# Scores and weights of a decoder's cross heads taken one PSUM bank at a time, with a new order of all five engines

## Chip, cores and metric

One core of one Trainium2 chip runs the whole program in one launch. The metric is the time of one execution on the device, in microseconds (us): the median of three runs before the change is 879.09 us (877.53 to 879.82).

## What is computed

Two decoder layers with a layer norm behind every residual, for 32 sequences of 128 tokens and width 128. Cut to what matters here:

```python
x = layernorm(x + mamba(x, ...))                 # norm 0
x = layernorm(x + cross_attention_1_head(x, ctx, mask, ...))   # norm 1
x = layernorm(x + expert_choice_mixture(x, ...))  # norm 2, 8 experts
x = layernorm(x + linear_attention_16_heads(x, ...))           # norm 3
x = layernorm(x + cross_heads(x, ctx, ctx, ...))  # norm 4, the "cross heads"
x = layernorm(x + top2_mixture(x, ...))           # norm 5, 6 experts

def cross_heads(query, key, value):               # 16 heads of 8 channels
    q = query @ Wq.T + bq;  k = key @ Wk.T + bk;  v = value @ Wv.T + bv
    scores = einsum('bhqd,bhkd->bhqk', q, k) / sqrt(8)
    return (softmax(scores) @ v) @ Wo.T + bo
```

## The kernel before

The 32 sequences are cut into 8 tiles of 4 sequences (512 columns), and a tile goes through both layers from end to end. Three lanes (g = 0, 1, 2) hold one tile each, so tiles 0, 3, 6 share lane 0, tiles 1, 4, 7 lane 1 and tiles 2, 5 lane 2. Every lane has its own SBUF buffers and two PSUM banks (`bank[g][0]` and `bank[g][1]`); two more banks are shared by all lanes, `bank_heads` (for the cross heads) and `bank_mamba`.

For each engine the program has a list of steps (the lists at the end of each engine's part, such as `run(pe, "pe", [...])`), and the table `TURNS` says in which order the engine takes them: each digit of an engine's string is a tile, and means the next step of that tile's list. Nothing else orders the work. Inside a step the engine waits on semaphores, so a step that isn't ready holds up all that stands behind it on that engine, of whatever tile. The letters `m` and `h` in the string of PE (TensorE) stand for a product of 128x128x512 in bf16 (line 496) that is written to `bank_mamba` or `bank_heads` and read by nobody; there are 288 of these unread products before.

Steps are named by stage: `m_` is Mamba, `c_` cross attention with one head, `f_` the expert choice mixture, `l_` linear attention, `x_` the cross heads, `e_` the last mixture.

The cross heads, for one tile:

- Queries and keys are kept to full precision as three bf16 parts each, high, middle and low. Written to DRAM and read back, they are stacked so that six products of the parts (6 x 8 channels = 48 rows) add up in one matmul. Even heads lie on partitions 0 to 47, odd heads on partitions 64 to 111. SyncE (SP) does it: `q_to_dram` writes a part once DVE or ACT has made it (line 415), `stack_q` waits for the landing and reads it back (line 445).
- First pass, `x_max` on PE (line 825): all scores of a sequence, to find each query's maximum per head. One of the 8 steps of a tile does 8 products of 128x128, taking an even and an odd head in turn, the even heads into one bank, the odd ones into the next (three banks go round, `scores_bank`). DVE reduces each bank to its maxima (`x_max` on DVE, line 975, 16 for a tile).
- The maxima, transposed on PE (`x_nmt`) and split in two parts on DVE (`x_shift`), are put under the queries as two more rows.
- Second pass, `x_weights` on PE (line 855): the same scores less the maximum, transposed, 8 steps of 8 products, even heads into bank 0, odd heads into bank 1 of the lane. ACT takes the exponential of each bank (`x_p`, line 1585). `x_values` (line 871) multiplies the weights by the values, and ACT moves the sums out (`x_sum`, line 1591).

In the second pass a step on PE waits until ACT has read both banks of the step before:

```python
else:
    pe.wait_ge(counted["x_p"][g], nth(i, g, "x_p", 2 * n - 1))
for m in range(4):
    for j in range(2):
        rows = slice(64 * j, 64 * j + SROWS)
        last = mm(bank[g][j][:, m * P:(m + 1) * P], k_set[rows, ...], q_set[rows, ...])
last.then_inc(counted["x_b"][g], 1)
```

Behind every residual, DVE takes a norm's mean and variance: the step `res` (or `c_res`, `f_res`, the last `e_acc`) adds the two halves of a tile to `R`, and then a step of its own, `norm_stats`, takes the statistics of the four sequences (line 982) and combines them (line 987).

Of the kernel before, what the change touches and what calls it, by code (L numbers as in the profile page):

```python
# [28 lines left out]
P = 128  # L29
# [82 lines left out]
           "x_a": 2 * GB, "x_amax": 4 * GB, "x_b": 2 * GB, "x_p": 4 * GB, "x_pv": 2 * GB,  # L112
# [7 lines left out]
        "0mmmmmmm000hh0h00hh02hh20hhhhhhhhhhhhhhhhh000hh0000hhh0hh010m0111010hhh01110hh0hh01hhhhhhhhhhh10hh0h01h0"  # L120
        "1111hhhhhhhhhhh0hhhhhh01000110000000010020011212010222121010hhhhhhhhhhhh0101h120hh02102hhhhh220hh021hhhh"
        "hh1hhhh2112h21212010101102100120102010100210001002m00200100100mmmm000110202m21mm10mm010012mmmm100mm01010"
        "00mm0002mm0002010120210101120212m12223123332311233221332211133113311313113121133111312133mm32213121132m3"
        "1321211231313212111mmmmmm3111mm1131231233212313223mm3233243244434223444342322334442224224244322322442222"
        "42324mmmmmm43342324223mm43424233223242424m224m2mm22232243243234423342434m3444354555453345554433454355335"
        "3533535335343355333534355mm54345343345mmm53543433453535434333mmmmmm5333mm3353454354543445354545554656665"
        "64566554466545446664466464644645644654464465546465mmmm546454456mm65445445464646m446m4mm44454465465465645"
        "564656m56665767776755776767565556755775575575775567755557567567mmmm76657565567mmm75765655675756756555mmm"
# [4 lines left out]
    "dve": (  # L133
        "00200020000020000100001000011011100110011011001000000110011111100021222211021100102201212001210111100212"
        "22221200200000000000002002021112212001100120120101112022102202012111011112011100110331111333133333332233"
        "23333311331312122321331233231222132133333133122322231222112221424222224444442444444433344443224422433233"
        "42443234343423244424442433423334433323332233253353355555553555445554555533553534344543553455435445434355"
        "55535543454454444344433444364644666666466665566566666666544554465456645545666455466466664556645556555645"
        "55445554775557777777757777766767775577575656676577567765766675657777577765676665766666655566666667777777"
        "66766776767766677777767767777777767766667777777777777777"  # L140
    ),
    "act": (
        "00000020020020000001110010111010011100100111010000000001000112201022210212021111022202001211112112121212"
        "00100100010021000001000100201022200010000110100000020002222032322333233231133231122111331132111311311121"
        "11123333121131131213133122121311111313333143433444344342244223423342442222242322432232222234442422432242"
        "23324342424222222424444254545455455453355433544335533353343335533333433455553433533534353553443435333335"
        "53555365655665666546446566455446644466544644444454454666546644456445445465466464444446466664766776777677"
        "65757556575555767755555755755566556776775655755765575775665657555557577777757776676676667676766766666766"
        "6667676767666666666666667777777777777777777776777777777777777777"
    ),  # L150
    "pool": (
        "00200020100100111101110001022220222011112011201333333222333123231444442433344243343255455554445535454453"
        "666666556564655645776777766677576765777776676777"
    ),
    "sp": (
        "01000000002001111111100111322222222222143333333333325444444444434565555555554766666666665577777777776677"
# [17 lines left out]
def decoder(nc, x, ctx_r, ctx_t, mask, w, out):  # L174
# [6 lines left out]
    with stack:  # L181
# [193 lines left out]
        def _(sp):  # L375
# [46 lines left out]
            def stacks_read(i, g):  # L422

                if number(i, g) >= SETS:
                    past, lane_ = divmod(number(i, g) - SETS, LANES)
                    sp.wait_ge(counted["x_b"][lane_], nth(past, lane_, "x_b", 2 * GB - 1))
# [58 lines left out]
        def _(pe):  # L485
# [319 lines left out]
            def x_max(n):  # L805

                b, s = n // 2, n % 2

                def step(i, g):
                    if n == 0:  # L810
# [6 lines left out]
                    if n == 5:  # L817
                        pe.wait_ge(*at(i, g, "x_nm_l0"))
                    if n >= 1:
                        pe.wait_ge(counted["x_amax"][g], nth(i, g, "x_amax", 2 * n - 1 if n == 4 else 2 * n - 2))  # L820
# [143 lines left out]
        def _(dve):  # L964
# [211 lines left out]
            def c_res(i, g):  # L1176
                dve.wait_ge(*at(i, g, "c_resid"))
                dve.wait_ge(*at(i, g, "c_rsum"))
                for b in range(GB):
                    if b % 2 == 0:  # L1180
                        dve.wait_ge(*at(i, g, f"c_out{b // 2}"))
# [610 lines left out]
```

## Time and profile before

| | |
|---|---|
| median of 3 runs | 879.09 us (877.53 to 879.82) |
| the profiled execution, its own time | 878.69 us |
| its span, from the first to the last instruction | 876.8 us |
| PE (matmul) busy | 812.2 us, 93% |
| DVE busy | 600.0 us, 68% |
| ACT busy | 458.9 us, 52% |
| POOL busy | 283.6 us, 32% |
| unread products, as the order has them | 288 |

An engine's busy time is the time in which at least one of its instructions ran. Matmuls overlap: the next one starts before the last one's result is out, so what a product costs PE is read from the starts of two that follow each other, not from its duration. Of the 288 unread products the trace has 288 weight loads and 243 products; the records of 45 products are missing. The times below are of the one profiled execution, in us from the start of its span.

### The profile page before, as it was taken

The numbers are of one execution on the slowest core, as the hardware profiler recorded it, in microseconds if no ns is written. First come the engines' busy times: TensorE is split into PE (matmuls) and PEld (weight loads), VectorE is DVE, ScalarE is ACT, GpSimd is POOL, SyncE is SP. The second block draws the span as 40 slices with busy tenths as digits, with TensorE's granted clock in tenths as the row PEclk, the third lists the DMA queues.
The fourth block names the chain that finished last, engine by engine and source line by source line (L and its number), as shares of the span: only waits on it lengthen the run. The fifth ranks groups of instructions, "written<-read, shape, count | busy, mean of one in ns | idle before, by whom it ended". The sixth has DMA issues, their size and how long they took to land.

```text
span 876.8 us, 20920 instructions
## 1 busy us (share of the span) xinstructions
PE 812.2 (93%) x8141; PEld 559.9 (64%) x8186; DVE 600.0 (68%) x2006; ACT 458.9 (52%) x856; POOL 283.6 (32%) x385
## 2 busy tenths in 40 slices
PE   5989989989999999999999999999999999899896
PEld 2447756765776667666776657665776668555545
DVE  4775588567777778687867777677866776275433
ACT  3453643654386554845376555856366553643532
POOL 2443451340435304542054404441055401430010
PEclk9999999999999999999999999999999999999999
DMA  8300023032103020042002120033000220131000
GB/s 312 125 1 14 14 60 85 4 74 77 33 5 95 16 73 3 3 121 73 2 3 86 37 73 3 15 102 80 1 3 27 73 73 3 42 72 48 3 12 13
DMA packets 24030, 42.89 MB, mean 49 GB/s; under 512 B 3182, under 2 KB 17404, under 8 KB 22140
## 3 DMA queue, kind: packets, MB, share of 16 engines
q1 hardware_dynamic: 23932, 41.55, 16.8%
q8 instruction: 65, 1.06, 0.5%
q14 instruction: 33, 0.27, 0.1%
HBM read 26.60 MB, written 14.68 MB: 47 GB/s over the span
## 4 chain that ended last, share of the span: by engine, by line
PE 64%; DVE 16%; ACT 13%; issue 5%; POOL 1%; DMA 0%; DVEq 0%; POOLq 0%; ACTq 0%
PE bank L928 8%; PE bank L943 8%; PE bank L708 6%; PE bank L727 5%; PE bank L509 4%; PE bank L504 3%; PE bank L647 3%; PE bank_heads L871 3%; ACT HF L1606 2%; PE bank L579 2%; DVE st L982 2%; PE bank L855 2%; DVE A L1052 2%; PE bank_mamba L592 2%; PE bank L605 2%
## 5 line engine op out<-in xcount | busy, mean ns | idle before, releaser
L1648 POOL TENSOR_TENSOR sm<-sm,neg_half 128x4 f32<-128x4 f32 x56 | 59.1, 1055 | 401.0 <-DVE sm L996 385.2
L1606 ACT ACTIVATE HF<-bank,w_columns 128x512 f32<-128x512 f32 x90 | 61.7, 685 | 94.7 <-PE bank L928 94.6
L928 PE MATMUL bank<-T,w_we 128*128 128x512 f32 x180 | 97.6, 624 | 10.1 <-ACT HF L1606 10.1
L943 PEld LDWEIGHTS bank<-w_we,HF 128*128 128x128 f32 x720 | 85.5, 192 | 13.0 <-issue 12.0
L943 PE MATMUL bank<-w_we,HF 128*128 128x128 f32 x720 | 89.2, 277 | 0.2 <-DVE R L1413 0.2
L1708 POOL TENSOR_SCALAR HF<-w_shapes,sm 128x128 f32<-128x128 f32 x64 | 50.7, 807 | 83.2 <-DVE sm L1245 83.2
L708 PE MATMUL bank<-A,w_w 128*128 128x128 f32 x480 | 67.9, 284 | 4.0 <-ACT HF L1541 2.7
L1413 DVE SCALAR_TENSOR_TENSOR R<-bank,sm,R 128x128 f32<-128x128 f32 x180 | 50.4, 341 | 29.9 <-PE bank L943 29.9
L975 DVE TENSOR_REDUCE sm<-bank 128x4 f32<-128x512 f32 x96 | 59.8, 641 | 15.2 <-PE bank_heads L825 8.9
L708 PEld LDWEIGHTS bank<-A,w_w 128*128 128x128 f32 x480 | 58.6, 191 | 13.3 <-ACT HF L1541 6.2
L727 PE MATMUL bank<-w_w,HT 128*32 128x128 f32 x1024 | 59.8, 273 | 0.5 <-issue 0.2
L727 PE MATMUL bank<-w_w,HF 128*32 128x128 f32 x1024 | 59.8, 274 | 0.0
L727 PEld LDWEIGHTS bank<-w_w,HT 128*32 128x32 f32 x1024 | 54.5, 110 | 5.0 <-issue 3.3
L727 PEld LDWEIGHTS bank<-w_w,HF 128*32 128x32 f32 x1024 | 54.4, 110 | 0.0
L1475 ACT ACTIVATE X<-R,sm 128x128 f32<-128x128 f32 x48 | 23.6, 492 | 43.4 <-DVE sm L1005 43.2
L1446 ACT ACTIVATE A<-bank 128x512 f32<-128x512 f32 (+1 forms) x40 | 23.9, 598 | 40.1 <-PE bank L504 23.5
L1655 POOL TENSOR_SCALAR X<-R,mv,sm 128x128 f32<-128x128 f32 x48 | 41.6, 867 | 8.5 <-POOL sm L1648 6.8
L928 PEld LDWEIGHTS bank<-T,w_we 128*128 128x128 f32 x180 | 27.2, 190 | 25.6 <-ACT HF L1606 21.8
L1687 POOL TENSOR_SCALAR PT<-w_shapes,sm 128x128 f32<-128x128 f32 x64 | 22.4, 371 | 59.6 <-DVE sm L1116 59.6
L982 DVE BATCH_NORM_STATS2 st<-R 128x6 f32<-128x128 f32 x192 | 41.4, 276 | 0.0
L496 PE MATMUL bank_mamba<-w_shapes 128*128 128x512 bf16 x137 | 39.1, 392 | 1.9 <-issue 0.9
L1585 ACT ACTIVATE PT<-bank 128x512 f32<-128x512 f32 x64 | 35.1, 595 | 7.1 <-PE bank L855 7.1
(247 smaller groups left out, 1875.6 us busy)
## 6 DMA issues: line engine op xcount, KB each, us to landing
KS<-k_parts SPq DMA_DIRECT2D x16, 384.0 KB
w_w<-in_w_w SPq DMA_DIRECT2D x2, 2048.0 KB, 12.4
k_parts<-PT SPq DMA_DIRECT2D x16, 256.0 KB, 2.4
q_parts<-HT SPq DMA_DIRECT2D x8, 384.0 KB, 2.6
QS<-q_parts SPq DMA_DIRECT2D x16, 192.0 KB
A<-in_x SPq DMA_DIRECT2D x8, 256.0 KB, 3.2
CT<-in_ctxT SPq DMA_DIRECT2D x8, 256.0 KB
A<-in_ctx SPq DMA_DIRECT2D x8, 256.0 KB, 3.7
```

What stands on the lines that cost most here:

```text
L496: mm(bank[0][k][:], dense[:, 0:P], dense, start=True, stop=True)
L708: last = mm(bank[g][choice_bank(i, g, e)][:, f * P:(f + 1) * P], wt["w1"][:, e, f * P:(f + 1) * P], A[6 + e // 4][g][:, e % 4, :], start=T ...
L727: last = mm(bank[g][1][32 * q:32 * q + 32, b * P:(b + 1) * P], hid, wt["w2"][:, 4 * half + q, f, :], start=(f == 0), stop=(f == FT0 - 1), ...
L928: mm(bank[g][up_bank(i, g, n)][:], wt["we1"][:, e, f * P:(f + 1) * P], flat(T[g]), start=True, stop=True).then_inc(counted["e_up"][g], 1)
L943: last = mm(bank[g][down_bank(i, g, e)][:, b * P:(b + 1) * P], HF[e % 2][g][:, f, b * P:(b + 1) * P], wt["we2"][:, e, f, :], start=(f == 0 ...
L975: return dve.tensor_reduce(out_, in_, AX.X, op, negate=negate)
L982: last = dve.bn_stats(st6[g][:, b, :], src[:, b, :])
L1413: last = dve.scalar_tensor_tensor(R[g][:, b, :], bank[g][down_bank(i, g, e)][:, b * P:(b + 1) * P], sm[6][g][:, b * NE1 + e:b * NE1 + e + ...
L1606: act.activation(HFW[g][:, 2 * (e % 2) + f, :], bank[g][up_bank(i, g, n)][:], ACT.Gelu, bias=col["b1"][:, n:n + 1]).then_inc(counted["e_ac ...
L1648: pool.tensor_tensor(sm[6][g][:, first:first + GB], sm[7][g][:, 0:GB], neg_half[:], ALU.pow)\
L1655: pool.tensor_scalar(X[g][:, GB - 1, :], R[g][:, GB - 1, :], mv[g][:, GB - 1, 0:1], sm[6][g][:, GB - 1:GB], ALU.subtract, ALU.mult)\
L1708: last = pool.tensor_scalar(HFW[g][:, h, b * P:(b + 1) * P], tok_row, sm[0][g][:, n:n + 1], sm[0][g][:, 8 + n:9 + n], ALU.is_equal, ALU.mult)
```

## The change

Five things are changed at once.

1. Both passes of the cross heads go bank by bank. A step of `x_max` and of `x_weights` now does the 4 products of one bank (all even or all odd heads) and there are 16 + 16 steps for a tile in place of 8 + 8. The products are the same. Each step waits for its own bank alone: in the second pass step k waits for the exponential of step k - 2, in the first pass for the maxima of step k - 3 (of k - 2 where the banks' turn shifts).
2. `norm_stats` takes the residual step into itself: first half of the residual, statistics of its two sequences, second half, statistics of the other two. DVE's lists get 6 steps shorter for a tile.
3. On SP the write of the low part of the queries now stands ahead of the first read: three writes, then the reads.
4. All strings of `TURNS` are new, for all five engines.
5. In PE's string there are 164 unread products in place of 288.

```diff
-            def x_weights(n):
-
-                b, s = n // 2, n % 2
+            def x_weights(k):
+                b, s, j = k // 4, k % 4 // 2, k % 2
...
-                    if n == 0:
-                        pe.wait_ge(counted["x_amax"][g], nth(i, g, "x_amax", 4 * GB - 2))
+                    if k < 2:
+                        pe.wait_ge(counted["x_amax"][g], nth(i, g, "x_amax", 4 * GB - 3 + k))
                     else:
-                        pe.wait_ge(counted["x_p"][g], nth(i, g, "x_p", 2 * n - 1))
+                        pe.wait_ge(counted["x_p"][g], nth(i, g, "x_p", k - 2))
                     q_set, k_set = stacks(i, g)
+                    rows = slice(64 * j, 64 * j + SROWS)
                     for m in range(4):
-                        for j in range(2):
-                            rows = slice(64 * j, 64 * j + SROWS)
-                            last = mm(bank[g][j][:, m * P:(m + 1) * P], k_set[rows, 4 * s + m, b * P:(b + 1) * P],
-                                      q_set[rows, 4 * s + m, b * P:(b + 1) * P], start=True, stop=True)
+                        last = mm(bank[g][j][:, m * P:(m + 1) * P], k_set[rows, 4 * s + m, b * P:(b + 1) * P],
+                                  q_set[rows, 4 * s + m, b * P:(b + 1) * P], start=True, stop=True)
                     last.then_inc(counted["x_b"][g], 1)
...
-            def norm_stats(n):
-                def step(i, g):
-                    stats_steps(i, g, R[g], f"n{n}", [at(i, g, f"n{n}_res{h}") for h in range(2)])\
-                        .then_inc(sig(f"n{n}_mom", g), 1)
+            def norm_stats(n, residual):
+
+                def step(i, g):
+                    for h in range(2):
+                        residual(i, g, h)
+                        dve.wait_ge(*at(i, g, f"n{n}_res{h}"))
+                        apart(dve)
+                        for b in range(2 * h, 2 * h + 2):
+                            last = dve.bn_stats(st6[g][:, b, :], R[g][:, b, :])
...
-                load_ctx_rows, k_to_dram, stack_k, q_to_dram("h"), q_to_dram("m"), stack_q("h"), q_to_dram("l"),
+                load_ctx_rows, k_to_dram, stack_k, q_to_dram("h"), q_to_dram("m"), q_to_dram("l"), stack_q("h"),
                 stack_q("m"), stack_q("l"), stack_shift(0), stack_shift(1), load_next, store,
...
-        "mmm7555mm5575675677656757mm7667776767676677667766mm66mmm76766m6676676766676mm67mm7mmmmmmmmmm6776766mmmmm"
-        "mmmmmmmmmm66mm66mm666mmmm7676767m66677676767m67677777mm77mm77mm77677mm77m777mm7mm7mmmmmmmmmmmmmmmm7mm7m7"
-        "77hhhhhhh7hhhhh77777777777777777"
+        "5576mm655756756765555mmmm5575575575557555555555555766657666775667576m76667776667666765756775666776566666"
+        "667666766666677666767656757557565676m7565566566566767777677767776777677757776777777777777777777776777757"
+        "676655757677565677577777777777777777"
```

How the instructions move is shown at three places. The first is the second pass on PE for tile 7 (lane 1), where `QS1,KS1` are the stacked queries and keys and `PT_1`, `HT_1` the weights that ACT made. Before, a step and the product with the values behind it:

```order
L855 MATMUL bank10<-QS1,KS1 128x128
L855 MATMUL bank11<-QS1,KS1 128x128
L855 MATMUL bank10<-QS1,KS1 128x128
L855 MATMUL bank11<-QS1,KS1 128x128
L855 MATMUL bank10<-QS1,KS1 128x128
L855 MATMUL bank11<-QS1,KS1 128x128
L855 MATMUL bank10<-QS1,KS1 128x128
L855 MATMUL bank11<-QS1,KS1 128x128
L871 MATMUL bank_heads<-PT_1,A47_1 32x128 x8
L496 MATMUL bank_mamba<-w_shapes 128x512
```

After (the lines have other numbers there, 852 for 855 and 868 for 871):

```order
L868 MATMUL bank_heads<-PT_1,A47_1 32x128 x8
L852 MATMUL bank10<-QS1,KS1 128x128 x4
L852 MATMUL bank11<-QS1,KS1 128x128 x4
L868 MATMUL bank_heads<-HT_1,A47_1 32x128 x8
L852 MATMUL bank10<-QS1,KS1 128x128 x4
L852 MATMUL bank11<-QS1,KS1 128x128 x4
```

Where banks 10 and 11 took turns by product, there are now four products in a row into one bank.

The second place is the end of PE's stream, from the rows of tile 7's sums (line 882, after: 879) to its gate of the last mixture (line 514). Before:

```order
L882 MATMUL bank10<-w_shapes,A03_1 128x128 x4
L882 MATMUL bank11<-w_shapes,A03_1 128x128 x4
L496 MATMUL bank_mamba<-w_shapes 128x512 x2
L504 MATMUL bank10<-w_shapes,A03_1 128x128 x4
L496 MATMUL bank_mamba<-w_shapes 128x512 x2
L647 MATMUL bank10<-w_wo1,A03_1 128x128 x2
L647 MATMUL bank11<-w_wo1,A03_1 128x128 x2
L496 MATMUL bank_mamba<-w_shapes 128x512 x16
L504 MATMUL bank11<-w_shapes,X1 128x128 x4
L496 MATMUL bank_mamba<-w_shapes 128x512 x2
L514 MATMUL bank10<-T1,w_wg 32x128 x4
```

After, where `T0`, `HF_0` belong to tile 6 and `T2`, `HF_2` to tile 5 (925 is 928 before, 940 is 943):

```order
L925 MATMUL bank20<-T2,w_we1 128x512
L504 MATMUL bank10<-w_shapes,A03_1 128x128 x4
L925 MATMUL bank00<-T0,w_we1 128x512
L647 MATMUL bank10<-w_wo1,A03_1 128x128 x2
L647 MATMUL bank11<-w_wo1,A03_1 128x128 x2
L940 MATMUL bank01<-w_we2,HF_0 128x128 x8
L925 MATMUL bank00<-T0,w_we1 128x512
L925 MATMUL bank20<-T2,w_we1 128x512
L940 MATMUL bank21<-w_we2,HF_2 128x128 x8
L504 MATMUL bank11<-w_shapes,X1 128x128 x4
L925 MATMUL bank20<-T2,w_we1 128x512
L514 MATMUL bank10<-T1,w_wg 32x128 x4
```

Unread products stood between tile 7's own steps; now the last mixtures of tiles 5 and 6 stand there.

The third place is SP's queue, the queries of tile 0. Before:

```order
L415 DMA q_parts0<-HT_0 128x3x512
L415 DMA q_parts0<-HT_0 128x2x512
L445 DMA QS0<-q_parts0 24x4096 x2
L415 DMA q_parts0<-HT_0 128x512
L445 DMA QS0<-q_parts0 16x4096 x2
L445 DMA QS0<-q_parts0 8x4096 x2
```

After:

```order
L415 DMA q_parts0<-HT_0 128x3x512
L415 DMA q_parts0<-HT_0 128x2x512
L415 DMA q_parts0<-HT_0 128x512
L445 DMA QS0<-q_parts0 24x4096 x2
L445 DMA QS0<-q_parts0 16x4096 x2
L445 DMA QS0<-q_parts0 8x4096 x2
```

The third write now goes ahead of the first read, which waits for the first write's landing.

## Rows read from the trace of the kernel before

**Rows 1.** The page, its span and part 1: busy us (share) xinstructions.

```profile
span 876.8 us, 20920 instructions
PE 812.2 (93%) x8141; PEld 559.9 (64%) x8186; DVE 600.0 (68%) x2006; ACT 458.9 (52%) x856; POOL 283.6 (32%) x385
```

**Rows 2.** The page, part 4: the chain that ended last, by engine.

```profile
PE 64%; DVE 16%; ACT 13%; issue 5%; POOL 1%; DMA 0%; DVEq 0%; POOLq 0%; ACTq 0%
```

**Rows 3.** Windows, all engines: window, us, busy us (instructions) by engine, granted clock, DMA.

```profile
0.00:760.00 760.00, 712.26 (x7312) 497.23 (x7347) 545.42 (x1817) 411.67 (x772) 265.37 (x367) 1.00 0.18 51
760.00:877.00 117.00, 99.93 (x830) 62.66 (x841) 54.54 (x189) 47.18 (x85) 18.20 (x19) 0.99 0.12 33
```

**Rows 4.** Windows, line 496 alone (unread products): PE busy, PEld (weight loads) busy.

```profile
0.00:760.00 760.00, 48.14 (x170) 19.85 (x204) 1.00 0.18 51
760.00:877.00 117.00, 18.89 (x73) 7.94 (x84) 0.99 0.12 33
```

**Rows 5.** Timeline of PE, one step of `x_max`: start us, duration us, instruction.

```profile
163.26 0.23 PE L825 MATMUL bank<-KS,QS 48*128 48x128 bf16 x1
163.26 0.23 PE L825 MATMUL bank_heads<-KS,QS 48*128 48x128 bf16 x1
...
163.44 0.22 PE L825 MATMUL bank<-KS,QS 48*128 48x128 bf16 x1
163.44 0.22 PE L825 MATMUL bank_heads<-KS,QS 48*128 48x128 bf16 x1
163.59 0.30 PE L727 MATMUL bank<-w_w,HT 128*32 128x128 f32 x2
```

**Rows 6.** Timeline of PE, a run of unread products and the product behind.

```profile
836.11 3.62 PE L496 MATMUL bank_mamba<-w_shapes 128*128 128x512 bf16 x16
839.82 0.33 PE L504 MATMUL bank<-w_shapes,X 128*128 128x128 f32 x1
```

**Rows 7.** Timeline of PE: tile 7 begins linear attention; its last mixture, up, down, up.

```profile
759.66 0.83 PE L504 MATMUL bank<-w_shapes,X 128*128 128x128 f32 x4 [0.52 <-DVE X L1008]
...
861.02 1.02 PE L928 MATMUL bank_mamba<-T,w_we 128*128 128x512 f32 x2
861.88 1.95 PE L943 MATMUL bank<-w_we,HF 128*128 128x128 f32 x16
863.66 1.02 PE L928 MATMUL bank<-T,w_we 128*128 128x512 f32 x2
...
867.16 1.95 PE L943 MATMUL bank<-w_we,HF 128*128 128x128 f32 x16
```

**Rows 8.** Timeline of ACT, tile 7's second pass: [idle before <- what ended it].

```profile
817.48 1.08 ACT L1585 ACTIVATE PT<-bank 128x512 f32<-128x512 f32 x2
819.06 1.08 ACT L1585 ACTIVATE HT<-bank 128x512 f32<-128x512 f32 x2 [0.49 <-PE bank L855]
820.64 1.08 ACT L1585 ACTIVATE PT<-bank 128x512 f32<-128x512 f32 x2 [0.49 <-PE bank L855]
```

**Rows 9.** Timeline of SP's queue, tile 4's queries; then DVE, their low part.

```profile
508.32 1.57 SPq L415 DMA_DIRECT2D q_parts<-HT  x2
510.96 0.72 SPq L445 DMA_DIRECT2D QS<-q_parts  x2
511.72 0.35 SPq L415 DMA_DIRECT2D q_parts<-HT  x1
...
509.51 0.69 DVE L1325 TENSOR_TENSOR HT<-A,HT 128x512 bf16<-128x512 f32 x1
```

**Rows 10.** Timeline of DVE, the last norm: statistics, then their combination.

```profile
870.20 0.86 DVE L982 BATCH_NORM_STATS2 st<-R 128x6 f32<-128x128 f32 x4
871.51 0.38 DVE L987 BATCH_NORM_AGGREGATE mv<-st 128x2 f32<-128x6 f32 x4 [0.46 <-DVE st L982]
```

**Rows 11.** Line 825, its weight loads and PE's wait for DVE; line 855, PE's waits for ACT.

```profile
L825 PEld LDWEIGHTS bank<-KS,QS x320: 92/94/97, 148.2 to 813.6; 48*128 48x128 bf16 x160
  DVE sm L975: 10.5, 16
...
  ACT PT L1585: 7.1, 11
  ACT HT L1585: 6.4, 13
```

More of the change, by code:

```diff
@@ L135 @@
[L135 to L139, printed above, removed]
@@ L145 @@
[L145 to L149, printed above, removed]
+        "00010000100001000020211011002100111011110010022221111102200100221000010122021022000001110110021101221212"
@@ L975, in rsum, with stats_steps @@
                 return dve.tensor_reduce(out_, in_, AX.X, op, negate=negate)
-            def stats_steps(i, g, src, pre, ready=(None, None)):
+            def stats_steps(i, g, src, pre):
                 for b in range(GB):
-                    if b % 2 == 0 and ready[b // 2]:
-                        dve.wait_ge(*ready[b // 2])
-                        apart(dve)
                     last = dve.bn_stats(st6[g][:, b, :], src[:, b, :])
@@ L988, in stats_steps @@
                 return last
-            def norm_stats(n):
+            def norm_stats(n, residual):
                 def step(i, g):
-                    stats_steps(i, g, R[g], f"n{n}", [at(i, g, f"n{n}_res{h}") for h in range(2)])\
-                        .then_inc(sig(f"n{n}_mom", g), 1)
+                    for h in range(2):
[4 more added lines that the diff above has]
+                            last = dve.bn_stats(st6[g][:, b, :], R[g][:, b, :])
+                    last.then_inc(sig(f"n{n}_stats", g), 1)
+                    dve.wait_ge(*at(i, g, f"n{n}_stats"))
+                    apart(dve)
+                    for b in range(GB):
+                        last = dve.bn_aggr(mv[g][:, b, :], st6[g][:, b, :])
+                    last.then_inc(sig(f"n{n}_mom", g), 1)
                     dve.wait_ge(*at(i, g, f"n{n}_mom"))
@@ L1174, in c_pt, with c_res @@
                 dve.tensor_copy(A[3][g], seqs(bank[g][0][:])).then_inc(sig("c_pt_sb", g), 1)
[L1176 to L1181, printed above, removed]
-                    last = dve.scalar_tensor_tensor(R[g][:, b, :], bank[g][b // 2][:, b * P:(b + 1) * P],
+            def c_res(i, g, h):
+                if h == 0:
+                    dve.wait_ge(*at(i, g, "c_resid"))
+                    dve.wait_ge(*at(i, g, "c_rsum"))
+                dve.wait_ge(*at(i, g, f"c_out{h}"))
+                for b in range(2 * h, 2 * h + 2):
+                    last = dve.scalar_tensor_tensor(R[g][:, b, :], bank[g][h][:, b * P:(b + 1) * P],
                                                     sm[2][g][:, b:b + 1], R[g][:, b, :], ALU.mult, ALU.add)
-                    if b % 2:
-                        last.then_inc(sig(f"n1_res{b // 2}", g), 1)
+                last.then_inc(sig(f"n1_res{h}", g), 1)
             def f_max(i, g):
@@ L1412, in step, with e_res @@
                     for b in range(GB):
-                        last = dve.scalar_tensor_tensor(
-                            R[g][:, b, :], bank[g][down_bank(i, g, e)][:, b * P:(b + 1) * P],
-                            sm[6][g][:, b * NE1 + e:b * NE1 + e + 1], R[g][:, b, :], ALU.mult, ALU.add)
-                        if e == NE1 - 1 and b % 2:
-                            last.then_inc(sig(f"n5_res{b // 2}", g), 1)
-                    if e < NE1 - 1:
-                        last.then_inc(counted["e_acc"][g], 1)
-                return step
+                        last = e_add(i, g, e, b)
+                    last.then_inc(counted["e_acc"][g], 1)
+                return step
+            def e_res(i, g, h):
+                if h == 0:
+                    dve.wait_ge(counted["e_down"][g], nth(i, g, "e_down", NE1 - 1))
+                    dve.wait_ge(counted["e_acc"][g], nth(i, g, "e_acc", NE1 - 2))
+                for b in range(2 * h, 2 * h + 2):
+                    last = e_add(i, g, NE1 - 1, b)
+                last.then_inc(sig(f"n5_res{h}", g), 1)
             run(dve, "dve", [
@@ L1581, in step @@
                 def step(i, g):
[L1582 removed]
+                    act.wait_ge(counted["x_b"][g], nth(i, g, "x_b", n))
                     if n >= 4:
```

132 lines of the change are left out of this document (74 added, 58 removed).

## The prediction

> **What bounds the kernel now.** The page comes first. PE is busy for 812.2 of 876.8 us, DVE for 68%, ACT for 52% [rows 1], and 64% of the chain that ended last is PE [rows 2]. So PE's stream sets the time, and the question for each part is what it adds to that stream, or takes from it. The windows say where the stream has room: up to 760 us PE is busy for 712.26 us, then for 99.93 of 117 [rows 3]. But part of that is unread products: 204 weight loads of line 496 stand in the first window and 84 in the second, with 48.14 and 18.89 us of PE time on record [rows 4]. In the last 117 us PE works on products that somebody reads for only 99.93 - 18.89 = 81.0 us, because little but tiles 6 and 7 is left. That end is the loosest part of the kernel.
>
> **Part 1, the steps bank by bank.** In a step of today, an even and an odd product start together (163.26 and 163.26), the fourth pair starts 0.18 us after the first, and other work starts at 0.33 us [rows 5]. So a pair costs 0.06 us, and leaving the step 0.15 us. Eight products cost what four would if they all used one half of the rows. That is what the change gives up: a step of four products of one half should still need 0.18 us for its starts, for half the work. There are 128 steps now, 128 x 0.33 = 42.2 us. In the new order the 256 steps stand in 127 unbroken runs (70 of two steps, 29 of one, 26 of three, two longer), and the 0.15 us is paid once for a run: 256 x 0.18 + 127 x 0.15 = 65.1 us. Where a run changes from even to odd heads, 129 times, the next product may start at once, as it does in a pair, or 0.06 us later, 7.7 us more. I take the first, since it is the same step from one half to the other as in the rows: **+22.9 us on PE**, at most +30.7. Seven of eight tiles pay before the end, 20.0 us; tile 7's share of 2.9 us falls in the end.
>
> The page "TensorE: Matmul & The Clock Gate" of the Trainium skill, section "The mechanism" in Part 3, speaks against this part: a weight load runs beside a product in flight only if the two use different groups of rows. The trace disagrees so far, since within one half the next product follows after 0.06 us with its weights loaded; by the page the step would be dearer, and that is rival D.
>
> **Part 2, the unread products and the order.** Sixteen of them start and the next product begins 3.71 us later, with a last one of 0.38 us; that is (3.62 - 0.38) / 15 = 0.216 us each [rows 6]. I split the run where tile 7 begins linear attention, at 759.7 us [rows 7].
>
> Before that point the order has 204 unread products now and 163 then: 44.1 us become 35.2. The rest of 759.7, less 7.7 until PE's first product, is 759.7 - 7.7 - 44.1 = 707.9 us of real steps and waits. The split adds 20.0 us. But steps of tile 5 leave this stretch: in the new order 11 up and 6 down projections of its last mixture stand behind that point, where before none did. From start to start, an up projection takes 861.88 - 861.02 = 0.86 us and a down projection 863.66 - 861.88 = 1.78 us [rows 7]. That is 9.5 + 10.7 = 20.1 us moved to the end (two small steps are left out). Real steps and waits stay at 707.9 + 20.0 - 20.1 = 707.8, if waits stay. The stretch takes 7.7 + 707.8 + 35.2 = **750.7 us, 9.0 less**. The gain here is the 41 unread products; if they only covered waits that remain, it is nothing. I take the gain, since finer steps and the shorter ways below shorten waits, and keep +8.9 us as a bound.
>
> From that point on, it is tile 7's own chain of 117.1 us, in which the new order has one unread product in place of 84. The real work there is 81.0 + 20.1 + 2.9 = 104.0 us. At the end PE is done at 867.16 + 1.95 = 869.1 us, 7.7 us before the last instruction [rows 7, 1]. If PE is as full as in the first window, 712.26 / 760 = 0.937 [rows 3], the end takes 104.0 / 0.937 + 7.7 = **118.7 us, 1.6 more**. It can't be under 104.0 + 7.7 = 111.7. Tile 5's last mixture thus costs almost nothing, because it takes the place of unread products.
>
> **Part 3, the small ones.** In tile 7's second pass ACT idles 0.49 us for PE between two pairs of banks, since PE may write only when both are read [rows 8]. With a bank of its own to wait for, it need not: up to 8 x 0.49 = 3.9 us of tile 7's chain. On SP the write of the queries' low part was issued at 511.72, though DVE had the data at 509.51 + 0.69 = 510.20; it stood behind the read that waited for the first landing [rows 9]. The new order can issue it 1.5 us sooner. Queued behind it now are the reads of the first part, 510.96 today: they wait for one more write, some 0.4 us if it is ready. Against that, DVE now waits for its own results twice more in a norm: between statistics and their combination such a wait is 0.46 us [rows 10]. It falls 48 times on DVE, at most 2 x 0.46 each, beside PE's work but for the norms of tile 7 (3 to 5), at most 2.8 us. I set these three against each other in the end: -3.9 - 1.5 + 2.8 = -2.6 at best use, and none of it in the sum, since PE has only 7 us of room in that stretch.
>
> **Sum.** 750.7 + 118.7 = 869.4 us of span. The profiled execution took 878.69 us, 1.9 more than its span: **871 us**, 0.9% under its own time and under the median of 879.09, which is 0.05% above the profiled execution. About 0.3% (2.6 us) is what a measurement of this kernel can tell from no change.
>
> **The rivals.**
>
> A, slower: in the end, tile 7's steps stand behind those of tiles 5 and 6 in PE's queue, one down projection of 1.78 us after another, and every hand-over to DVE or ACT and back misses its turn. Then tile 5's 20.1 us and the 2.9 us come on top of the chain: 117.1 + 23.0 = 140.1, in all 750.7 + 140.1 + 1.9 = 893 us. It decides from 126 us for the end, 8.9 more than now: there the gain of the first stretch is gone. For it: a fixed order can't let a ready step pass. Against it: 36 of those 117 us are free of real work today.
>
> B, no change: the 41 products before that point covered waits, and the waits remain: 871 + 8.9 = 880 us.
>
> C, much faster: on PE's side, the first pass waits 10.5 us for DVE and the second 7.1 + 6.4 us for ACT, 24.0 us in all [rows 11]. The new waits let PE go one bank ahead. If half of it goes, 859 us; if all, 847.
>
> D, much slower: weights are not loaded beside a product of the same half. A weight load takes 94 ns [rows 11], and in 256 steps three products follow one of their own half: 768 x 0.094 = 72 us, 943 us. Against it stand rows 5, where the loads of one half are hidden behind that same half's last product, each 0.06 us long.
>
> **How the numbers follow.** Forecast 0.40, with 864 to 878 from its own bounds (the end at 111.7, the dearer change of halves); A 0.20; B 0.17; C 0.20; D 0.03. A small part of the forecast, 0.06, lies within 0.3% of no change. Faster: 0.34 + 0.20 = 0.54; the same: 0.06 + 0.17 = 0.23; slower: 0.23. The range reaches to the better half of A (tile 5's work partly on top) and to the likelier part of C: 855 to 889 us. It leaves out D, the worst of A and the best of C, some 0.18.
>
> **What would show it.** Right: steps of the two passes with starts 0.06 us apart and all four in one bank, 0.33 us alone and about 0.51 for two in a row; PE's busy time with line 496 left out some 20 us higher; tile 7 beginning linear attention near 751 us, and about 119 us from there to the end; the granted clock of the last window still 0.99 [rows 3]. Wrong: starts 0.1 us or more apart (D); the end near 140 us, with PE idle before tile 7's steps (A); the first stretch still at 760 us with new PE idle time where the unread products stood (B).

## The result and the profile after

The changed kernel is slower: 886.28 us in the median of 12 runs (881.40 to 891.14) against 878.68 for the kernel before (12 runs, 877.53 to 879.82), a ratio of 1.0084 (95% interval 1.0063 to 1.0105). The forecast was 871. Its runs also scatter by 1.1%, where the kernel before scatters by 0.3%.

The profiled execution of the changed kernel took 885.75 us. Its page: span, busy times, granted clock in 40 slices, and the chain that ended last, by engine.

```profile
span 884.0 us, 20731 instructions
PE 813.0 (92%) x8062; PEld 568.4 (64%) x8062; DVE 608.8 (69%) x2006; ACT 488.0 (55%) x878; POOL 283.4 (32%) x385
PEclk9999999989999988999999999999999999999998
PE 52%; DVE 22%; ACT 11%; issue 4%; DMA 4%; POOL 1%; SPq 1%; DVEq 0%; POOLq 0%; ACTq 0%
```

Against [rows 1, 2]: PE is on record as busy as before, though it has 124 unread products less (26.8 us at 0.216 us each). (The trace before lacks the records of 45 products; run e5 below, with the same products all on record, has 819.2 us.) PE's share of the chain fell from 64% to 52%, DVE's rose from 16% to 22%, that of DMA from 0% to 4%. So the kernel waits more, and for the most part it waits for DVE. DVE's busy time is up by 8.8 us, with the same 2006 instructions.

The windows, cut where tile 7 begins linear attention, all engines (columns as in rows 3):

```profile
0.00:767.00 767.00, 706.81 (x7181) 494.45 (x7181) 544.49 (x1780) 427.92 (x776) 262.73 (x365) 0.98 0.18 51
767.00:884.00 117.00, 106.19 (x885) 73.96 (x882) 64.34 (x227) 60.06 (x103) 20.64 (x21) 0.98 0.14 35
```

That point, in PE's timeline, answers to the first of rows 7:

```profile
767.14 0.83 PE L504 MATMUL bank<-w_shapes,X 128*128 128x128 f32 x4
```

The end took 884.0 - 767.1 = 116.9 us, where the forecast said 118.7. The early stretch took 767.1, where it said 750.7. The whole miss lies ahead of tile 7's linear attention.

Three things can be read there. The first is TensorE's granted clock. Windows of the changed kernel around its falls (the last three columns are granted clock, DMA share, GB/s):

```profile
120.00:125.00 5.00, 4.65 (x15) 2.37 (x16) 3.71 (x9) 0.50 (x1) 0.00 (x0) 0.66 0.00 0
172.00:179.00 7.00, 4.13 (x31) 2.40 (x29) 6.97 (x12) 1.16 (x3) 6.16 (x7) 0.99 0.25 85
179.00:186.00 7.00, 6.85 (x40) 4.76 (x41) 5.57 (x14) 1.52 (x4) 0.00 (x0) 0.52 0.09 30
...
320.00:326.00 6.00, 4.05 (x34) 2.08 (x34) 5.63 (x22) 1.69 (x3) 2.98 (x2) 0.97 0.00 1
326.00:333.00 7.00, 6.41 (x30) 5.17 (x28) 5.63 (x28) 1.38 (x3) 1.12 (x2) 0.54 0.10 37
...
349.00:357.00 8.00, 5.62 (x26) 2.47 (x27) 6.01 (x24) 6.00 (x11) 6.01 (x14) 0.57 0.01 3
357.00:767.00 410.00, 385.93 (x4261) 278.02 (x4259) 295.60 (x978) 237.06 (x430) 139.94 (x183) 1.00 0.16 41
```

The fall at 120 us stands in the kernel before too (its window from 119 to 123 us has 0.57). The other three are new: near 179, 326 and 349 us the clock goes from its upper level of 2.4 GHz to its lower of 1.2 for most of the window, and 7 x 0.48 + 7 x 0.46 + 8 x 0.43 = 10.0 us of full clock are gone. What PE did ahead of the first and the last of them, in its timeline:

```profile
175.44 0.71 PE L768 MATMUL bank<-HF,A 128*128 128x129 f32 x4 [1.23 <-DVE A L1277]
176.08 0.41 PE L825 MATMUL bank<-KS,QS 48*128 48x128 bf16 x8
176.31 0.38 PE L825 MATMUL bank_heads<-KS,QS 48*128 48x128 bf16 x4
178.24 0.66 PE L504 MATMUL bank<-w_shapes,X 128*128 128x128 f32 x4 [1.54 <-DVE X L1016]
...
351.38 0.60 PE L835 MATMUL bank_heads<-w_shapes,sm 128*16 128x128 f32 x2 [3.00 <-DVE sm L975]
```

It stood idle, waiting for DVE, for 1.23 and 1.54 us, and for 3.00 us. No unread product fills these waits; near 326 and 349 us the order has both shared banks in use, and the letters `m` and `h` know no other.

The second thing is the norms. One norm on DVE in the changed kernel, tile 3's second:

```profile
347.75 0.60 DVE L1189 SCALAR_TENSOR_TENSOR R<-bank,sm,R 128x128 f32<-128x128 f32 x2
348.46 0.48 DVE L996 BATCH_NORM_STATS2 st<-R 128x6 f32<-128x128 f32 x2
348.86 0.59 DVE L1189 SCALAR_TENSOR_TENSOR R<-bank,sm,R 128x128 f32<-128x128 f32 x2
349.56 0.48 DVE L996 BATCH_NORM_STATS2 st<-R 128x6 f32<-128x128 f32 x2
350.15 0.38 DVE L1001 BATCH_NORM_AGGREGATE mv<-st 128x2 f32<-128x6 f32 x4
350.56 0.17 DVE L1004 TENSOR_SCALAR sm<-mv 128x4 f32<-128x4 f32 x1
350.64 0.68 DVE L975 TENSOR_REDUCE sm<-bank_heads 128x4 f32<-128x512 f32 x1
```

Each half of the statistics waits for its own residual sum (0.11 us from 348.35 to 348.46, and again 0.11), and sum and statistics alternate. From the first sum to the end of the combination are 350.53 - 347.75 = 2.78 us. The last line is the reduction that PE waited 3.00 us for: it stood behind this norm.

The third is ScalarE (ACT) and its table loads, instructions that compute nothing of the result. In the groups by line, the largest group of them is now

```profile
L1619 ACT ACT_TABLE_LOAD x21 | 26.9, 1283 | 1.2 <-PE bank L940 0.9
```

and over all lines there are 76 loads of 1.283 us where there were 54: 28 us more on ScalarE, which the forecast had not counted. The order of turns settles their number: e2 below, the old code in the new order, has 76 too.

The DMA's new share of the chain has a wait of PE behind it, for the queries read back:

```profile
PE bank L825 <- DMA QS<-q_parts: 3.0, 4, 1.1
```

In e1 below, which has the new queue of SP in the order before, PE has no wait of this kind over 0.2 us. So it comes with the new order; no run takes the change of the queue alone.

### The profile page after: what moved, and what is told of

Read it like the earlier page. It is cut to its first block, busy times and chain, and to the rows that moved or that the text cites. A ratio compares the mean times of both kernels' runs of the same rounds, so it can differ in the third digit from the quotient of the medians.

```text
span 884.0 us, 20731 instructions
## 1 busy us (share of the span) xinstructions
PE 813.0 (92%) x8062; PEld 568.4 (64%) x8062; DVE 608.8 (69%) x2006; ACT 488.0 (55%) x878; POOL 283.4 (32%) x385
## 4 chain that ended last, share of the span: by engine, by line
PE 52%; DVE 22%; ACT 11%; issue 4%; DMA 4%; POOL 1%; SPq 1%; DVEq 0%; POOLq 0%; ACTq 0%
PE bank L925 6%; PE bank L940 6%; PE bank L727 5%; PE bank L708 5%; PE bank L509 3%; PE bank L504 3%; DVE sm L975 3%; DVE st L996 3%; DMA QS<-q_parts 3%; PE bank L647 3%; PE bank_heads L868 2%; PE bank L852 2%; ACT L1619 1%; DVE R L1411 1%; ACT HF L1619 1%
## 5 line engine op out<-in xcount | busy, mean ns | idle before, releaser
L996 DVE BATCH_NORM_STATS2 st<-R 128x6 f32<-128x128 f32 x192 | 46.9, 285 | 10.1
L852 PE MATMUL bank<-QS,KS 50*128 50x128 bf16 x512 | 38.9, 220 | 2.0 <-ACT PT L1598 0.6
```

Source lines behind the costliest of these rows:

```text
L852: last = mm(bank[g][j][:, m * P:(m + 1) * P], k_set[rows, 4 * s + m, b * P:(b + 1) * P], q_set[rows, 4 * s + m, b * P:(b + 1) * P], start= ...
L996: last = dve.bn_stats(st6[g][:, b, :], R[g][:, b, :])
```

## The experiments

All runs are medians beside runs of the kernel before on the same chip (878.3 to 878.7 us). Ratios are to those.

**The code and the order apart.** e1 takes the changed code in the order before, e2 the old code in the changed order.

```diff
 # e1: the order before; in PE's string, wherever a digit is a step of x_max or x_weights
-  2
+  22
 # e1: in DVE's string, the six digits of a tile for the residual sums go, the statistics' digits stay
 # e2: the reverse, in the changed strings
```

> The changed code (split steps, merged norm steps, queries written out first) in the order of turns of the kernel before, with its 288 unread products: each step of eight products becomes two turns side by side, each residual sum moves to its statistics' turn. Theory O (the loss lies in the new order, which leaves waits of more than 1 us without unread products and lets the clock fall): 878 us, within 3 of the kernel before, mean granted clock 0.996, run times scattered by under 0.4%. Theory S (the split and the merge themselves cost, by the waits ahead of x_max and x_weights that rose by 13 us): 886 to 892 us with the clock still at 0.996.

> The mirror image: the code of the kernel before in the changed order of turns, with its 164 unread products (a pair of split turns becomes one turn of eight at the place of the later, each merged turn a residual sum and its statistics side by side). Theory O: 884 to 889 us, with the clock falls of the changed kernel, mean clock 0.981 to 0.990. Theory S: 876 to 880 us.

e1: 904.26 us, 1.0285 (1.0266 to 1.0304), clock 0.985 to 0.994. e2: 907.35 us, 1.0329 (1.0310 to 1.0348), clock 0.970 to 0.983. Both are slower than either kernel, so neither theory holds: code and order belong together, and some edit of the code costs 26 us where the order was not made for it. In e2 the steps that are not split stand out among PE's waits:

```profile
PE bank L854 <- ACT PT L1584: 10.5, 16, 1.2
PE bank L824 <- DVE sm L974: 9.5, 14, 0.8
```

In the changed kernel PE's waits of these two kinds are 0.6 us (2 times) and 0.4 us (2 times). So the new order needs the split, as far as e2 goes, which puts each whole step at the place of its later half.

**Which edit.** e5 splits the passes alone, e6 merges the norms alone, both in the order before.

> The kernel before with the two passes alone split into 32 steps (each turn of eight products becomes two turns of four side by side; same waits as the changed kernel). Run e1, all three edits in the order before, gave 904.3 us, with 5 waits of up to 2.0 us ahead of x_v (L648, for the residual sum on DVE) and three falls of the clock. Theory M (the merge of the residual sums with their statistics makes that loss, the split is free, as two split steps side by side start within 0.34 us): 876 to 881 us. Rival S (the split makes it): 890 to 904 us.

> The kernel before with the residual sums merged into their statistics alone, at the statistics' turn; in 8 of the 48 cases that lies one or two turns later on DVE, for tiles 1, 2, 3, 4 and 6 ahead of x_v. Theory M: x_v waits 8 us in all and the clock falls behind these waits, 892 to 905 us. Rival S: 877 to 881 us.

e5: 878.16 us, 0.9998 (0.9989 to 1.0007; 11 runs). In the order before the split is free, and worth nothing by itself. e6: 904.13 us, 1.0286 (1.0273 to 1.0300). The merge makes all of e1's loss; the split and SP's new queue, which e1 has besides, add nothing there. PE's waits in e6 (us in total, times, longest):

```profile
PE bank L647 <- DVE R L1030: 7.6, 5, 2.0
PE bank L504 <- DVE X L1016: 7.6, 7, 2.0
```

The first is `x_v`, which waits for the residual sum on DVE, as expected. So e9 put the merged turns where the sums had stood, ahead of the other tiles' turns.

> As run e1 (all three edits of the code in the order before, 288 unread products), but each merged turn stands where the residual sum stood, not where its statistics stood. Theory O (the edits are free where DVE keeps its order, and the changed kernel's loss lies in its order of turns): 876 to 881 us with the clock at 0.996. Rival M (merging itself costs, wherever it stands): 890 to 905 us.

e9: 904.32 us, 1.0295 (1.0282 to 1.0308). The same loss at the earlier place: the wait for the sum is gone, but PE now waits for the norm's rows instead:

```profile
PE bank L505 <- DVE X L1017: 15.7, 13, 2.0
```

So it is not the place of the turn. What both have in common is what stands inside it: sum, statistics, sum, statistics. e13 takes out only this alternation, in the changed kernel; e15 does so in e1; e14 is e13 with the 22 unread products of e12 (below).

```diff
                     for h in range(2):
                         residual(i, g, h)
+                    for h in range(2):
                         dve.wait_ge(*at(i, g, f"n{n}_res{h}"))
```

> The changed kernel, all else the same, but within each merged turn on DVE both residual sums come first and then the statistics, as in the kernel before; the changed kernel does a sum, its half of the statistics, the other sum, the other half. Theory M (the alternation puts 0.2 to 0.5 us into each of 48 norms, and these lie on the path here as they do in the order before): 862 to 874 us. Rival O (the changed order was made with the alternation and hides it; the loss is the lost cover of 124 unread products): 883 to 889 us.

> Run e1 (the changed code in the order before, 904.3 us) with both residual sums ahead of the statistics. It still has the split, the queries written out first, and residual sums one or two turns later in 8 of 48 cases. Theory M: 877 to 883 us. Rival T (the later turn ahead of x_v costs, not the alternation): 895 to 905 us.

> Run e13 with the 22 unread products of run e12 (14 ahead of tile 1's l_ctx and tile 2's f_xt, 8 ahead of tile 3's third m_yb). Theory M: 2 to 4 us under e13 by the clock, 859 to 872 us. Rival O: 879 to 884 us, as e12.

e13: 877.41 us, 0.9981 (0.9969 to 0.9994; 11 runs), 8.9 us under the changed kernel at the same clock (0.980 to 0.989 against 0.979 to 0.991). e14: 876.25 us, 0.9978 (0.9962 to 0.9994; 12 runs). e15: 885.58 us, 1.0073 (1.0060 to 1.0086), 18.7 us under e1. The same norm in e13's timeline:

```profile
345.83 1.12 DVE L1190 SCALAR_TENSOR_TENSOR R<-bank,sm,R 128x128 f32<-128x128 f32 x4
346.87 0.86 DVE L997 BATCH_NORM_STATS2 st<-R 128x6 f32<-128x128 f32 x4
347.83 0.38 DVE L1002 BATCH_NORM_AGGREGATE mv<-st 128x2 f32<-128x6 f32 x4
```

Now 348.21 - 345.83 = 2.38 us, 0.40 less for the same operations: instructions that need nothing of each other overlap (the statistics start 0.08 us before the last sum is done), and the waits for the sums cost nothing. Not every norm gains as much: from the first sum to the end of the combination, all 48 norms take 124.3 us together in the changed kernel's trace and 108.5 in e13's, 15.8 us less or 0.33 each (e1 and e15: 122.3 and 106.8). In the changed order 8.9 us of this come out in the time, the rest is hidden. e15's gain of 18.7 us is larger than its 15.5; its clock is higher too (0.994 to 0.996, e1 0.985 to 0.994). In e13 DVE's busy time falls from 608.8 to 601.4 us, and its share of the chain from 22% to 18%:

```profile
PE 813.0 (93%) x8062; PEld 569.5 (65%) x8062; DVE 601.4 (69%) x2006; ACT 487.6 (56%) x878; POOL 282.8 (32%) x385
PE 58%; DVE 18%; ACT 11%; issue 4%; DMA 3%; POOL 1%; SPq 1%; DVEq 0%; POOLq 0%; ACTq 0%
```

In e15, 7 us remain over the kernel before, where `x_v` still waits 4.4 us for sums that stand one or two turns later. e13 lies between the ranges of the two theories, and so does e14; e13's gain is half of what theory M said for it, so the alternation is not all. e15 lies 2.6 us over M's range.

The page "VectorE: DVE Perf Modes" of the Trainium skill, section "The DRAIN you can't avoid", says that a semaphore between chained operations costs nothing extra. No run here takes a semaphore away, so that is not tested. The rows show what the order costs with the same semaphores: where an independent instruction could have stood between, there is a pause of 0.11 us and the overlap is lost.

**What unread products are worth.** e4 and e10 take them out of the kernel before, ahead of tile 7's linear attention and behind it; e11 takes those ahead of it out of the changed kernel.

```diff
 # letters m and h of PE's string, in the stretch named
-  ...mm7m777hhhhhhh7hhhhh7...
+  ...777777...
```

> The kernel before without the 204 unread products ahead of tile 7's linear attention (44 us of TensorE's issue time at 0.216 us each); the 84 behind it stay. Theory F (each stands in a wait that is there anyway): 877 to 882 us as far as the clock stays, plus about 3 us for each fall of 6.8 us that comes where they stood, so 880 to 895 us and a lower clock. Rival P (each costs its issue time, as the forecast took for 41 of them): 835 to 850 us.

> The kernel before without the 84 unread products behind the start of tile 7's linear attention (18.1 us of issue time); the 204 ahead of it stay. Theory F (they stand in waits): 877 to 881 us, plus about 3 us for each fall of the clock of 6.8 us in the end stretch. Rival P (each costs its issue time): 860 to 865 us. In the changed kernel the same products gave way to 20 us of tile 5's mixture, and the end stretch took 116.9 us against 117.1.

> The changed kernel without its 163 unread products ahead of tile 7's linear attention, against run e4, the kernel before without its 204 there (890.8 us, clock 0.975). If the order of the real work alone were better in the changed kernel, as the forecast's 9 us of the early stretch supposed: 878 to 886 us. Theory F (the order of the real work gains nothing, the unread products stand in waits and hold the clock): 889 to 900 us, clock 0.965 to 0.98.

e4: 890.76 us, 1.0126 (1.0104 to 1.0147). e10: 886.76 us, 1.0093 (1.0080 to 1.0106). e11: 896.42 us, 1.0224 (1.0201 to 1.0248), the clock at 0.950 to 0.966. Taking out 44.1, 18.1 and 35.2 us of PE's work made the kernel 12, 8 and 10 us slower. In e10 the place is plain (windows, columns as above):

```profile
0.00:759.00 759.00, 715.14 (x7344) 496.94 (x7344) 545.25 (x1817) 411.24 (x771) 264.94 (x367) 1.00 0.18 51
759.00:886.00 127.00, 96.55 (x758) 62.95 (x758) 54.81 (x190) 47.91 (x86) 18.64 (x19) 0.84 0.11 30
```

Where the products were, the granted clock falls to 0.84 of full, and the end takes 127 us, not 117. F holds: unread products stand in waits, and they hold the clock. e4's own runs say the same: 885.31 us at a mean clock of 0.982 and 891.97 at 0.972 would make some 876 us at 0.996, the value usual for the kernel before. That is an estimate, from two runs; by it the lower clock is e4's whole loss, and at the same clock the 44.1 us of products cost only some 2. As it stands, the changed kernel without its early ones (e11) is 5.7 us slower than the kernel before without them (e4), so the products don't cover a gain. The two differ in their norms as well; what the order of the real work alone is worth, without the alternation and without unread products, was not tried.

**The falls of the clock.** e7 adds 14 unread products ahead of 179 us, e12 8 more ahead of 326 us. e3 adds e7's 14 and also moves two steps on PE.

```diff
 # PE's string: e7, e3 and e12 ahead of tile 1's l_ctx(1) and tile 2's f_xt
+  mmmmmm
+  mmmmmmmm
 # e12 alone, ahead of tile 3's m_yb(2); "a" writes bank 0 of lane 1
+  aaaaaaaa
 # e3 alone: tile 1's e_down(5) moved behind m_yb(1), tile 4's m_rows ahead of tile 2's x_nmt(1)
```

> The changed kernel with 14 more unread products in the two waits ahead of 178.9 us, and two steps of other tiles moved into the waits ahead of 325.6 and 349.5 us (tile 1's last expert product, tile 4's m_rows), where both shared banks are in use and no unread product could stand. Theory C (three falls of the granted clock to half make some 9 of the 886 us): at least one fall of 6.8 us goes, so clock 0.988 or more and 877 to 883 us. Rival W (the waits alone make the loss, the clock falls lie in waits anyway): 885 to 889 us, whatever the clock.

> The changed kernel with 6 more unread products ahead of tile 1's second l_ctx step and 8 ahead of tile 2's f_xt, nothing else (3.0 us of issue time). In run e3 the falls of the clock at 120.8 and 178.9 us were gone with them, but a moved step held DVE up and made a wait of 4.6 us. Theory C (a fall costs what it takes from TensorE): the clock rises by about 0.004 and the time falls by 2 to 4 us, 882 to 884.5 us. Rival W (the lost clock lies in waits): 886 to 889 us.

> Run e7 with 8 more unread products ahead of tile 3's third m_yb step, where both shared banks are in use: they write bank 0 of the lane that tile 1 has left, behind a wait on tile 1's last GELU. Theory C: the fall of the clock at 325 us is gone in most runs, mean clock 0.992 or more (e7: 0.986 to 0.994), 880 to 883 us. Rival (the products delay m_yb by their 1.7 us as much as the clock gives back): 884 to 886 us.

e3: 889.26 us, 1.0127 (1.0112 to 1.0141), over the ranges of both theories. The fall at 179 us was gone, but DVE stood 4.6 us waiting for the moved expert product, and PE's `m_yb` as long for DVE: a moved step drags along whoever waits for it in order. e7: 884.05 us, 1.0065 (1.0051 to 1.0079), 2.2 us under the changed kernel for 3.0 us more of work; in its trace the granted clock is 1.00 from 118 to 126 us, from 172 to 186 and also from 320 to 334, where nothing was added. e12: 882.34 us, 1.0055 (1.0035 to 1.0075), clock 0.987 to 0.995. Both times lie where theory C put them, with a clock above the changed kernel's, though only three of e12's nine runs reach the 0.992 that C named. Their intervals overlap that of the changed kernel, so what the fillers are worth is not settled by these two runs.

**ScalarE's tables.** e8 exchanges turns on ScalarE so that it loads its table 64 times.

```diff
 # ACT's string, one of nine places: tile 3's l_kexp and tile 2's e_gelu(4)
-  32
+  23
```

> The changed kernel with ScalarE's turns regrouped by at most three places so that its function table is loaded 64 times instead of 76 (before: 54), 12 x 1.283 = 15.4 us less of ScalarE. Theory A (the 22 further loads are part of what TensorE waits for): 878 to 883 us. Rival (ScalarE is busy 55% and the loads lie in its idle time): 885 to 889 us.

e8: 915.01 us, 1.0398 (1.0368 to 1.0428). Both theories missed. ScalarE was busy for 15 us less (472.6 against 488.0), and yet all waited for it. At the place shown in the cut, in ScalarE's timeline:

```profile
418.11 0.69 ACT L1619 ACTIVATE HF<-bank,w_columns 128x512 f32<-128x512 f32 x1 [3.84 <-PE bank L925]
```

The GELU that was moved ahead was not ready. ScalarE stood idle for 3.84 us with tile 3's exponential behind it, and PE then waited 4.74 us for DVE, which works on that exponential. What the 22 further loads cost is left open: these turns can't be regrouped without such waits. The run shows only that when a turn comes can weigh more than 15 us of an engine's busy time.

**The rest of the way.** e16 is e14 with the reduction of 350.64 us ahead of the norm it stood behind; e17 adds 7 unread products ahead of `m_out`.

```diff
 # DVE's string: tile 3's second norm and tile 2's x_max(15)
-  32
+  23
```

> Run e14 (876.3 us) with two turns exchanged on DVE: tile 2's last reduction of the first pass ahead of tile 3's second norm, which it stood behind. In run e13 TensorE waits 2.61 us there for it (L835 for L975), the longest wait after the start, with falls of the clock next to it at 335 and 349 us. Theory C (single waits bring the falls down): the wait is under 1 us, the clock 0.992 or more, 871 to 875 us. Rival (the norm of tile 3 is late instead, and the clock falls elsewhere): 875.5 to 878 us.

> Run e16 with 7 more unread products ahead of tile 3's m_out, inside which TensorE waits 1.8 us for DVE (1.5 us of issue time; they write bank 0 of the lane that tile 1 has left). Theory C: within 1 us of e16 or 1 to 2 us under it, clock 0.993 or more. Rival (they delay m_out's first half by their own time): 1 to 2 us over e16.

e16: 876.21 us, 0.9975 (0.9954 to 0.9996; 12 runs). e17: 876.08 us, 0.9975 (0.9958 to 0.9993; 12 runs). No gain over e14: in e16 the rival came true, the norm is late instead, and PE waits for its rows; e17's time is within theory C's 1 us of e16, its clock (0.985 to 0.996) mostly under C's 0.993. PE's wait in e16:

```profile
PE bank L508 <- DVE X L1021: 5.4, 5, 3.0
```

The runs of e16 and e17 show how time and clock go together. Each has one run at a mean granted clock of 0.996, the value usual for the kernel before: 871.70 and 871.64 us. Their slowest, at 0.983 and 0.985, take 882.15 and 880.76. That the clock makes the time, and not some longer waits both, is likely, since all runs of a kernel have the same instructions, but it is not shown by itself. e13, e14, e16 and e17 beat both kernels, the kernel before by about 0.2%, with intervals that end just under 1; which of the four is fastest can't be told.

## Why the prediction was wrong

**The step that failed first is part 3's "none of it in the sum", where the merged norms were counted as nothing.** The bound on their price held, "at most 2 x 0.46" for a norm, against 0.33 measured in the mean and 0.40 in the norm shown, but not for the reason given: the 0.46 of [rows 10] is the last norm's alone, while in the other 55 places of that trace the combination starts 0.10 us after the statistics, and the lost overlap was not in the price at all. The place was wrong: "beside PE's work but for the norms of tile 7". Each norm stands between one product of a tile and its next, on an engine whose turns are fixed, so it is on the way of all eight tiles. The alternation cost 8.9 us here (886.28 - 877.41) and 18.7 in the order before, where a part goes with the clock. The forecast had read DVE's 68% as room. The page's chain, with DVE at 16% before [rows 2], said that DVE was already on it.

**Part 1 was mis-sized.** +22.9 us was forecast. A lone step takes 0.32 us to the next product, as forecast (0.33). But two steps in a row need not take 0.51:

```profile
819.65 0.41 PE L852 MATMUL bank<-QS,KS 50*128 50x128 bf16 x8
819.99 0.38 PE L835 MATMUL bank_heads<-w_shapes,sm 128*16 128x128 f32 x2
```

That is 0.34 us for both, as one step of eight took before [rows 5]. PE runs products of different halves side by side across the border of two steps, even where one step is tile 3's last of the first pass and the other its first of the second:

```profile
472.19 0.23 PE L825 MATMUL bank_heads<-KS,QS 48*128 48x128 bf16 x1
472.21 0.23 PE L852 MATMUL bank<-QS,KS 50*128 50x128 bf16 x1
472.26 0.22 PE L825 MATMUL bank_heads<-KS,QS 48*128 48x128 bf16 x1
472.27 0.22 PE L852 MATMUL bank<-QS,KS 50*128 50x128 bf16 x1
```

With the least values of the trace, 29 runs of one step (0.32), 70 of two (0.34), 26 of three (0.55) and two longer come to about 49 us against 42.2: without waits 6 or 7 us more, not 22.9. This error, of some 16 us, went against the others, and e5 shows the split free in time in the order before. With waits it is more: only 29 of the 70 runs of two took under 0.40 us, and their median is 0.57, since the second step often waits for its own bank. So the runs take 75.7 us in the trace against 50.7 before, where such waits mostly stood ahead of a step and so outside this count. That the difference, 25 us, is close to +22.9 is chance. So is the sign named for this part, PE's busy time without line 496 "some 20 us higher": it is 813.0 - 47.5 = 765.5 us against 812.2 - 67.0 = 745.2, but up to 10 us of the 20.3 are the slower clock of the new falls.

Rival D is out: in the 29 lone steps the four products of one half start within 0.18 us, as [rows 5] had it, though each has its own weights. The rule on weight loads of the page "TensorE: Matmul & The Clock Gate" of the Trainium skill, Part 3, section "The mechanism", does not show as a price here.

Rival C had little to win. Its 24.0 us are idle time of TensorE's weight loads and products together [rows 11]; in the list of waits of the kernel before PE itself waited 4.8 us at these two lines, for DVE or ACT:

```profile
PE bank_heads L825 <- DVE sm L975: 2.2, 4, 0.5
PE bank L855 <- ACT HT L1585: 2.0, 5, 0.6
PE bank L855 <- ACT PT L1585: 0.6, 1, 0.6
```

Part 3's gain on ACT, 3.9 us in tile 7 alone, came out smaller: ACT's idle time for PE before these exponentials, over all tiles, fell from 13.9 to 9.9 us.

**Part 2 took the unread products as work.** "I take the gain" was the choice, and rival B the other. Removing 41 of them, and moving 20.1 us of tile 5 out of the stretch, gained nothing. The stretch is 767.1 - 759.7 = 7.4 us longer. The 41 products' 8.9 us and the 20.1 us are gone from it and the falls of the clock add 10.0, so with at most 6 us for the split PE waits 7.4 + 8.9 + 20.1 - 10.0 - 6 = 20 us more, or up to 26 if the split costs nothing there. What the alternation cost is among these waits. The runs without unread products (e4, e10, e11) show the same: what leaves PE's stream comes back as waiting. So the mechanism of B came true; its 880 us lacked the clock and the norms.

**The clock was missing.** The sign "the granted clock of the last window still 0.99" was looked for in the end, where it nearly held (0.98), and not in the stretch that lost its cover. In the changed kernel's 12 runs, 891.14 us goes with a mean clock of 0.979 and 881.40 with 0.991. By these two, a run at 0.996 would take some 877 us, an estimate: about 9 of the 886 us. The scatter goes with the clock too, which differs from run to run.

**What held.** The end: 116.9 us against 118.7, tile 5's work in place of the 83 unread products. Rival A is out. That 886 us still lies inside the stated 855 to 889 is luck: the range went so far up for A's sake. With the alternation gone and the clock at 0.996 one run of e16, its fastest of 12, does take 871.7 us, close to the forecast, but by errors that cancel: 16 us too much for the split, and for PE's waits some 11 to 17 too little (the 20 to 26 less the alternation's 8.9). That run also has 22 unread products more than the changed kernel.

## What to carry to other kernels

Before an operation is called hidden beside the busiest engine, ask what the engine that runs it has on the chain that ended last; in a fixed order 0.33 us on such an engine, 48 times, can come out in the time by more than half. When steps of a sum and of its statistics are put together, issue the independent ones first: the alternation alone cost 9 us here for the same instructions, and 19 in the order before. Products that nobody reads cost their issue time only where PE has no wait to fill; taking them out can cost the clock, so look at the waits that they covered before counting them as a gain.

## What the hardware showed beyond that

- Two steps of four products on different row halves, issued one after the other, ran together where both were ready: 0.34 us for two against 0.32 for one.
- On DVE, in the norms, an instruction that waits for the one before it started 0.10 to 0.11 us after its end (the last norm's combination 0.46), one that doesn't some 0.08 us before it.
- Waits of 1.23 and 1.54 us close together, and one of 3.00 us, had falls of TensorE's clock to half next to them. Within the runs of one kernel (e16) the time goes from 871.70 us at a mean clock of 0.996 to 882.15 at 0.983.
